# Values projected plainly and outputs turned two heads at a time, epsilon moved into the moments, shorter first quantisation, new order

### Which function is being tuned?

```python
# x is (16, 128, 128); in the stack HEADS = 8, DIM_HEAD = 64, WINDOW = 64
def _layernorm(x):      # (mean and variance over the last axis, eps 1e-5)
    ...
def _layer(x, wqkv, qs, ksc, wo, lg, lb, w1, b1, w2, b2):
    h = shift_token(x)                       # the upper 64 features moved by one token
    q, k, v = jnp.split(h @ wqkv, 3, axis=-1)
    q, k, v = (to_heads(q), to_heads(k), to_heads(v))
    q = l2norm(q) * qs
    k = l2norm(k) * ksc
    q, k = rotary_xpos(q, k)
    o = local_attention(q, k, v)             # softmax(q k^T + mask) v
    o = o.transpose(0, 2, 1, 3).reshape(b, n, INNER)
    x = x + o @ wo
    h = shift_token(x)
    mu, var = h.mean(-1, keepdims=True), h.var(-1, keepdims=True)
    h = (h - mu) / jnp.sqrt(var + 1e-05) * lg + lb
    a, g = jnp.split(h @ w1 + b1, 2, axis=-1)
    return x + (a * jax.nn.gelu(g, approximate=False)) @ w2 + b2

def act_quant(x):                            # on the normed input of the last block
    scale = 127.0 / jnp.clip(jnp.max(jnp.abs(x), axis=-1, keepdims=True), 1e-05)
    return jnp.clip(jnp.round(x * scale), -128, 127) / scale
```

### Which lines change?

- "vo" and the tile head_wvo go. "pv" is one product of the turned tokens with the plain value weights, 512 columns wide, for a batch and layer.
- A new step "oT" makes, for four heads of a batch, each head's output turned (64 features by 128 tokens): four products, two heads side by side in the upper and lower 64 output partitions. A copy of 128x256 on ScalarE or VectorE takes the result to SBUF.
- "wo" then needs two products of 128x128 for four heads instead of four, with the plain output weights, whose heads are reordered on the host (even heads first).
- The epsilon comes in as a third set of moments with no elements, placed at the start of the kernel; the instruction that added it goes, and GpSimd takes its power from the variance directly.
- In the first quantisation the reciprocal is taken of the largest centred magnitude before the deviation is known, the factor 127 is multiplied in by ScalarE beside it ("c127"), and 1/127 by the copy that follows the transpose.
- In the second layer the sum that the shifted half waits for is made first.
- ORDER and the choice of the engine for the copies (ON_VECTOR) are new all through; of ORDER only some lines are shown here.

```diff
-           "wqk0": 2 * INNER, "wvT": LAYERS * 4 * 128, "wo": LAYERS * 4 * 128, "w1": LAYERS * 2 * HID,
+           "wqk0": 2 * INNER, "wv": LAYERS * INNER, "wo": LAYERS * 4 * 128, "w1": LAYERS * 2 * HID,
...
+EVEN_FIRST = (0, 2, 4, 6, 1, 3, 5, 7)
...
         for t in range(4):
-            put("wvT", (4 * l + t) * 128, i["L0_ffn_wqkv"][l][:, 2 * INNER + 128 * t:2 * INNER + 128 * t + 128].T)
-            put("wo", (4 * l + t) * 128, i["L0_ffn_wo"][l, 128 * t:128 * t + 128])
+            put("wo", (4 * l + t) * 128, i["L0_ffn_wo"][l].reshape(HEADS, DH, D)[list(EVEN_FIRST[2 * t:2 * t + 2])].reshape(128, D))
+        put("wv", INNER * l, i["L0_ffn_wqkv"][l][:, 2 * INNER:].reshape(D, HEADS, DH)[:, list(EVEN_FIRST)].reshape(D, INNER))
...
 
 ORDER = """
...
-    warm.8 small coef warm.9 mask.0.0 agg.0 warm.10 vo.0 norm.0 agg.1 yT.0.0 magnitudes warm.11 pk.0.0 norm.1 pv.0.0.0
...
-    rot.0.1.1 rot.0.1.0 vo.1 add.0.1.1 scores.0.0 pv.0.1.1 sm.0.0.0 ss.0.1.0 kn.0.1 tq.0.1 sm.0.0.1 pv.0.1.0 mask.0.1
-    nm.0.0.0 tk.0.1 vg nm.0.0.1 scores.0.1 pT.0.0.0 mask.1.1 sm.0.1.0 sm.0.1.1 pT.0.0.1 nm.0.1.0 wo.0.0 pT.0.1.0
...
-    gu.1.0.2 ks hT.1.1 vr down.1.0 z_moments.0 gu.1.1.0 gu.1.1.1 gu.1.1.2 kw zn.0 down.1.1 z_moments.1 zT.0 hb.0.1 s1.0
...
+    scores.0.0 warm.12 rot.0.1.1 add.0.1.1 warm.13 sm.0.0.0 kn.0.1 sm.0.0.1 nm.0.0.0 warm.14 tk.0.1 pv.0.0 pT.0.0.0
+    scores.0.1 ss.0.1.0 nm.0.0.1 sm.0.1.0 pT.0.0.1 oT.0.0.0 sm.0.1.1 ks oT.0.0.1 nm.0.1.0 wo.0.0 qs nm.0.1.1 hm.0.0
...
+    gu.1.0.0 xn.1.1 gu.1.0.1 gu.1.0.2 hT.1.1 down.1.0 z_moments.0 gu.1.1.0 gu.1.1.1 gu.1.1.2 hb.1.0 zn.0 down.1.1
+    z_moments.1 zT.0 s1.0 s2.0 vs zn.1 zT.1 p1.0 vc.0 p1T.0 p2.0 a.0 s1.1 s2.1 p1.1 p2.1 mix.0 quant.0 warm.16 p1T.1
...
 """
...
-EITHER = ("nm", "pT", "pv", "tk", "tq", "vo", "add", "sm", "hqT", "hq", "kn")
+EITHER = ("nm", "pT", "pv", "tk", "tq", "oT", "add", "sm", "hqT", "hq", "kn")
 
 ON_VECTOR = {tuple([word.split(".")[0], *map(int, word.split(".")[1:])]) for word in """
-    add.1.1.1 hq.0.0 hq.1.0 hqT.0.0 hqT.0.1 hqT.1.1 kn.0.0 kn.0.1 nm.0.1.0 nm.1.0.1 nm.1.1.0 nm.1.1.1 pT.0.0.1 pT.1.0.1
-    sm.0.0.0 tk.0.1 tq.1.1
+    add.0.1.1 hq.1.0 hq.1.1 hqT.1.1 kn.0.1 kn.1.1 nm.0.0.1 oT.0.0.0 oT.0.0.1 oT.1.0.0 oT.1.0.1 oT.1.1.0 pT.0.0.1
+    pT.1.0.0 pT.1.0.1 pT.1.1.0 sm.1.1.1 tk.0.1 tk.1.1
 """.split()}
...
+        subtracted_ready = Signal(sem("mean_subtracted"), keys_of("mix"))
+        centred_ready = Signal(sem("centred_times_127_ready"), keys_of("mix"))
+        y1_ready = Signal(sem("attended_tokens_ready"), [(b,) for l, b in keys_of("wo") if l == LAYERS - 1])
...
             def search_deviations():
                 pool.wait_ge(svar_ready, 1)
-                pool.tensor_tensor(rstd[:, :], vareps[:, :], minus_half[:, 0:NB], ALU.pow).then_inc(srstd_ready, 1)
+                pool.tensor_tensor(rstd[:, :], meanvar[:, :, 1], minus_half[:, 0:NB], ALU.pow).then_inc(srstd_ready, 1)
 
             def deviations(name):
                 def deviation(*key):
                     a, b = CHUNKS[key[0]] if name in ("z_moments", "mix") else (key[-1], key[-1] + 1)
                     pool.wait_ge(*var_ready.after(name, *key))
-                    pool.tensor_tensor(rstd[:, a:b], vareps[:, a:b], minus_half[:, 0:b - a], ALU.pow).then_inc(rstd_ready.sem, 1)
+                    pool.tensor_tensor(rstd[:, a:b], meanvar[:, a:b, 1], minus_half[:, 0:b - a], ALU.pow).then_inc(rstd_ready.sem, 1)
                 return deviation
...
             def moments(src, batches):
 
                 for b in batches:
-                    last = dve.bn_stats(stats[:, b, :], src(b))
+                    last = dve.bn_stats(stats[:, b, 0:6], src(b))
                 last.then_inc(dsteps.sem, 1)
                 dve.wait_ge(*dsteps.next())
                 for b in batches:
                     last = dve.bn_aggr(meanvar[:, b, :], stats[:, b, :])
-                last.then_inc(dsteps.sem, 1)
-                dve.wait_ge(*dsteps.next())
-                a, b = batches[0], batches[-1] + 1
-                return dve.tensor_scalar(vareps[:, a:b], meanvar[:, a:b, 1], LN_EPS, None, ALU.add)
+                return last
 
             def normalise(src, dst, batches):
...
                 dve.wait_ge(*banks.full("wo", l, b))
                 u = banks.of("wo", l, b)[:, 0:128]
                 if l == LAYERS - 1:
+                    dve.wait_ge(*banks.taken("down", l - 1, b))
+                    dve.tensor_tensor(unshifted(l, b), u, y0[:, b, :], ALU.add).then_inc(y1_ready.sem, 1)
                     dve.wait_ge(*xs_ready.after(b))
-                    dve.tensor_tensor(xs[:, b, :], u, xs[:, b, :], ALU.add)
+                    dve.tensor_tensor(xs[:, b, :], u, xs[:, b, :], ALU.add).then_inc(*banks.frees("wo", l, b))
+                    return
                 dve.tensor_tensor(unshifted(l, b), u, y0[:, b, :], ALU.add).then_inc(*banks.frees("wo", l, b))
 
             def shifted_moments(l, b):
 
                 dve.wait_ge(*banks.taken("wo", l, b))
-                dve.bn_stats(half_stats[:, b, 0, :], y1[:, l, b, 0:DHALF])
+                dve.bn_stats(half_stats[:, b, 0:6], y1[:, l, b, 0:DHALF])
                 dve.wait_ge(*banks.full("hs", l, b))
-                dve.bn_stats(half_stats[:, b, 1, :], banks.of("hs", l, b)[:, 0:DHALF]).then_inc(dsteps.sem, 1)
+                dve.bn_stats(half_stats[:, b, 6:12], banks.of("hs", l, b)[:, 0:DHALF]).then_inc(dsteps.sem, 1)
                 dve.wait_ge(*dsteps.next())
-                dve.bn_aggr(meanvar[:, b, :], half_stats[:, b, :, :].rearrange("p n s -> p (n s)")).then_inc(dsteps.sem, 1)
-                dve.wait_ge(*dsteps.next())
-                dve.tensor_scalar(vareps[:, b:b + 1], meanvar[:, b:b + 1, 1], LN_EPS, None, ALU.add).then_inc(var_ready.sem, 1)
+                dve.bn_aggr(meanvar[:, b, :], half_stats[:, b, :]).then_inc(var_ready.sem, 1)
 
...
-            def values(l, b, g):
-                dve.wait_ge(*banks.full("pv", l, b, g))
-                dve.tensor_copy(vx[:, b, g, :, :].rearrange("p h d -> p (h d)"), banks.of("pv", l, b, g)[:, :]).then_inc(
-                    *banks.frees("pv", l, b, g))
-
-            def values_to_output(l):
-                for g in range(2):
-                    dve.wait_ge(*banks.full("vo", l, g))
-                    dve.tensor_copy(head_wvo[:, l, g, :], banks.of("vo", l, g)[:, :]).then_inc(*banks.frees("vo", l, g))
-
+            def values(l, b):
+                dve.wait_ge(*banks.full("pv", l, b))
+                dve.tensor_copy(v[:, b, :, :, :].rearrange("p s a d -> p (s a d)"), banks.of("pv", l, b)[:, :]).then_inc(
+                    *banks.frees("pv", l, b))
+
+            def outputs_turned(l, b, s):
+                dve.wait_ge(*banks.full("oT", l, b, s))
+                dve.tensor_copy(out_turned[:, b, s, :, :].rearrange("p q i -> p (q i)"), banks.of("oT", l, b, s)[:, 0:256]).then_inc(
+                    *banks.frees("oT", l, b, s))
 
...
                     dsteps.sem, 1)
                 dve.wait_ge(*dsteps.next())
                 moments(lambda b: x3[:, b, :], batches_of(c)).then_inc(var_ready.sem, 1)
+                dve.wait_ge(*var_ready.after("mix", c))
                 for n in batches_of(c):
                     last = dve.tensor_scalar(centred[:, n, :], x3[:, n, :], meanvar[:, n, 0:1], None, ALU.subtract)
-                last.then_inc(dsteps.sem, 1)
+                last.then_inc(subtracted_ready.sem, 1)
+                dve.wait_ge(*subtracted_ready.after(c))
+                dve.tensor_reduce(amax[:, 0, a:b], centred[:, a:b, :], AX.X, ALU.max, apply_absolute_value=True).then_inc(
+                    dsteps.sem, 1)
                 dve.wait_ge(*dsteps.next())
-                dve.tensor_reduce(amax[:, 0, a:b], centred[:, a:b, :], AX.X, ALU.max, apply_absolute_value=True).then_inc(
-                    absmax_ready.sem, 1)
+                dve.reciprocal(amax[:, 1, a:b], amax[:, 0, a:b]).then_inc(absmax_ready.sem, 1)
 
             def quantised_tokens(c):
 
                 dve.wait_ge(*absmax_ready.after(c))
                 dve.wait_ge(*rstd_ready.after("mix", c))
                 for b in batches_of(c):
-                    last = dve.tensor_scalar(amax[:, 2, b:b + 1], amax[:, 0, b:b + 1], rstd[:, b:b + 1], 1e-5, ALU.mult, ALU.max)
+                    dve.tensor_scalar(amax[:, 2, b:b + 1], rstd[:, b:b + 1], 1e5, amax[:, 1, b:b + 1], ALU.mult, ALU.min)
+                    last = dve.tensor_scalar(amax[:, 3, b:b + 1], amax[:, 0, b:b + 1], rstd[:, b:b + 1], 1e-5, ALU.mult, ALU.max)
                 last.then_inc(dsteps.sem, 1)
                 dve.wait_ge(*dsteps.next())
-                a, b = CHUNKS[c]
-                dve.reciprocal(amax[:, 1, a:b], amax[:, 2, a:b]).then_inc(dsteps.sem, 1)
-                dve.wait_ge(*dsteps.next())
+                dve.wait_ge(*centred_ready.after(c))
                 for b in batches_of(c):
-                    dve.tensor_scalar(amax[:, 3, b:b + 1], amax[:, 2, b:b + 1], 1.0 / 127.0, None, ALU.mult)
```

(122 more changed lines are left out.)

24 lines of the change are left out of this document (12 added, 12 removed).

### What did one profiled run look like?

One profiled execution on the slowest core, in us unless ns is written; L12 is line 12 of the kernel. 1 busy time (PEld: TensorE's weight loads), 2 busy tenths in 40 slices (PEclk: granted clock), 3 DMA queues, 4 the chain that ended last, 5 costly groups with the idle time before them and its releaser, 6 DMA issues.

```text
span 105.7 us, 2015 instructions; the slowest of 8 cores (105.0 to 105.7 us)
## 1 busy us (share of the span) xinstructions
PE 95.8 (91%) x624; PEld 67.6 (64%) x624; DVE 80.0 (76%) x272; ACT 60.0 (57%) x171; POOL 38.2 (36%) x55
## 2 busy tenths in 40 slices
PE   6999999899999999889999998599579989999980
PEld 2386467545774687677636576499468868766740
DVE  3326877699999596899979979997857756887481
ACT  0520120577669997856565999395376674353440
POOL 5320000328988807020298839504822200220000
PEclk9999999999999999999999999999999999999999
DMA  2989999994000000000000000000000000000001
GB/s 57 139 229 316 338 259 298 311 342 188 0 0 0 9 0 0 0 0 0 0 6 0 0 3 3 0 0 6 0 0 1 0 0 9 0 0 0 0 3 50
DMA packets 2828, 6.78 MB, mean 64 GB/s; under 512 B 353, under 2 KB 1661, under 8 KB 2561
## 3 DMA queue, kind: packets, MB, share of 16 engines
q1 hardware_dynamic: 2076, 5.78, 18.4%
q10 hardware_dynamic: 741, 0.87, 3.3%
HBM read 6.52 MB, written 0.13 MB: 63 GB/s over the span
## 4 chain that ended last, share of the span: by engine, by line
PE 45%; DVE 29%; ACT 17%; issue 5%; POOL 1%; DVEq 0%; ACTq 0%
ACT prob L1208 10%; PE bank L1762 5%; PE bank L1353 4%; PE bank L1354 4%; DVE ssq L891 3%; PE bank L1568 3%; DVE t_cos L904 3%; DVE t_sin L905 2%; PE bank L1559 2%; DVE xn L967 2%; PE bank L1497 2%; PE bank L1537 2%; DVE gel L974 2%; PE bank L1611 2%; PE bank L1602 1%
## 5 line engine op out<-in xcount | busy, mean ns | idle before, releaser
L672 POOL TENSOR_TENSOR rstd<-vareps,minus_half 128x1 f32<-128x1 f32 x10 | 5.9, 589 | 38.5 <-DVE vareps L738 29.4
L678 POOL TENSOR_TENSOR rnorm<-ssqc,minus_half 128x8 f32<-128x8 f32 x8 | 13.9, 1739 | 9.4 <-DVE ssqc L893 9.2
L1208 ACT ACTIVATE prob<-bank,nmax,rnorm 128x128 f32<-128x128 f32 x32 | 14.2, 463 | 1.7 <-DVE nmax L934 1.7
L1353 PE MATMUL bank<-zeros 128*128 128x512 bf16 x20 | 9.1, 455 | 1.0 <-DVE zeros L1142 1.0
L1578 PE MATMUL bank<-vx,probT 128*128 128x128 f32 x64 | 8.6, 282 | 1.1 <-DVE probT L1006 1.1
L1354 PE MATMUL bank<-zeros 128*128 128x512 bf16 x20 | 9.1, 455 | 0.0
L1578 PEld LDWEIGHTS bank<-vx,probT 128*128 128x128 f32 x64 | 7.7, 191 | 1.7 <-issue 1.3
L1497 PE MATMUL bank<-wqk_weights,yT 128*128 128x512 f32 x16 | 8.2, 606 | 0.3 <-ACT yT L1178 0.3
L1568 PE MATMUL bank<-head_wvo,yT 128*128 128x512 f32 x16 | 8.3, 599 | 0.0
L1602 PE MATMUL bank<-hT,w_weights 128*128 128x128 f32 (+1 forms) x48 | 6.4, 280 | 0.5 <-ACT hT L1223 0.5
L696 POOL TENSOR_TENSOR prob<-prob,rinv 128x256 f32<-128x256 f32 x8 | 4.8, 611 | 5.6 <-DVE rinv L942 5.6
(11 more groups left out here) (281 smaller groups left out, 237.4 us busy)
## 6 DMA issues: line engine op xcount, KB each, us to landing
wqk_weights<-weights_in SPq DMA_DIRECT2D x1, 1536.0 KB, 18.0
wvT_weights<-weights_in SPq DMA_DIRECT2D x1, 1024.0 KB, 11.5
tap_w<-rows_in SPq DMA_DIRECT2D x1, 768.0 KB, 12.3
w_weights<-weights_in SPq DMA_DIRECT2D x1, 682.0 KB, 15.0
wqk_weights<-weights_in SPq DMA_DIRECT2D x1, 512.0 KB, 9.3
q<-weights_in SPq DMA_DIRECT2D x2, 256.0 KB, 11.6
cst<-constants_in ACTq DMA_DIRECT2D x1, 320.0 KB, 8.5
cst<-constants_in ACTq DMA_DIRECT2D x1, 256.5 KB, 6.9
```

The costliest lines, as they stand in the source:

```text
L678: pool.tensor_tensor(rnorm[:, b, heads], ssqc[:, b, heads, 0], minus_half[:, :], ALU.pow).then_inc(rnorm_ready.sem, 1)
L1208: last = act.activation(prob[:, b, s, h, :], banks.of("sim", l, b, s)[:, h * 128:h * 128 + 128], ACT.Exp, bias=nmax[:, b, n:n + 1], scale= ...
L1353: pe.matmul(u[:, :], zeros[:, :], zeros[:, :].unsqueeze(1).to_broadcast([128, 4, 128]), start=True, stop=True).then_inc(*banks.fills("warm ...
```

### How fast was the old version?

| | |
|---|---|
| time, median of 3 (lowest to highest) | 107.64 us (107.58 to 107.99) |
| the profiled execution's own time | 107.45 us |
| span of the slowest core in it | 105.7 us |
| TensorE busy | 95.8 us, 91% |
| weight loads busy | 67.6 us |
| VectorE busy | 80.0 us, 76% |
| ScalarE busy | 60.0 us, 57% |
| GpSimd busy | 38.2 us, 36% |
| chain that ended last, by engine | TensorE 45%, VectorE 29%, ScalarE 17%, issue 5%, GpSimd 1% |
| granted TensorE clock, slowest core | 1.0 of full |

### What was expected?

Attention bound by a chain from TensorE to ScalarE's exponentials and back, set by TensorE's queue from 27.7 to 30.7 us. Terms -2.1, -0.5, +1.2, -0.8, -0.3 sum to -2.5, giving 105.1 us, range 103.2 to 107.1.

### What happened to the run time?

Faster: a run takes 1.5% less time than it did.

The changed kernel takes 106.22 us (median of 9 runs, 105.58 to 107.22) against 107.64 us before; the ratio is 0.985, with a 95% interval of 0.981 to 0.990. It is faster, by 1.4 us of the 2.5 us forecast, and inside the range.

The account below looks back on a forecast made before the run.

Parts of the forecast that it names:

- the 2.5 us forecast: Whole kernel: the sum of the forecast's terms, -2.5 us, with an uncertainty of 1.5 for the new order.
- the smaller TensorE work ahead of the exponentials: Stack's attention: about 10.8 us of TensorE work taken away, net 2.2 to 6.2 us less busy; less counts on the chain.
- two groups of products leave the stretch ahead of layer 0's first exponential: First layer: the second layer's "vo" (1.09 us) and one value product (1.05 us) leave ahead of the exponentials: -2.1.
- one value product less in layer 1: Second layer: one later value product is worth about -0.5, since ScalarE follows closely.
- the half-array products run at the pace of "vo" or, if not side by side, of "wo": Turned outputs' 32 products given back, twice as many instructions: 4.6 us side by side, 8.6 us one after the other.
- a copy and two more products behind the last half of a batch: Last half of a batch: products, a copy and two more products cost +0.6 in each of two layers, +1.2.
- the epsilon instruction leaves five places and the quantisation loses two short steps: Chain: epsilon leaves five places at 0.17 each, -0.8; quantisation loses steps of 0.17 and 0.15, -0.3.
- the new order counts as nothing: Whole kernel: the new order of work is counted as zero, with an uncertainty of 1.5.

Follow-up runs that it names:

- its opening filled: Changed kernel with the opening of the kernel before (context's transform first, three more products with zeros than the changed opening), against the kernel before: 105.62 us, ratio 0.979.

### Why the forecast held in its direction and was wrong in its steps

The main cause of the measured gain (0.985, interval 0.981 to 0.990) is not the smaller TensorE work ahead of the exponentials, on which the forecast rested, but that two VectorE instructions of the chain no longer meet a long product on GpSimd (a collision: the VectorE instruction ends only with GpSimd's). The new order and the new choice of engines, which the forecast had counted as nothing, brought that about. In the kernel before, the scaled maximum of the scores took 1.25 us (0.16 us elsewhere) and a half of the normed tokens 1.40 us (0.30 us elsewhere), each until a 1.27 us product of the convolution's tap weights ended. With that product alone cut from 512 to 8 columns the kernel before took 105.54 us instead of 107.74 us, 2.2 us less. In its trace 1.1 us came out of the exponentials of layer 1 and 1.0 us out of the way from there to the turned norm, and every other stretch stayed the same within 0.1 us. In the changed kernel neither instruction is held up: the first is made in another form (four instructions, 0.58 us together), which is the choice of engines, and the second takes 0.30 us, with no such product beside it. With every other part of the change in the old order and with the old choice of engines the kernel took 111.47 us, and the first collision was there again.

That these 2.2 us are about the whole difference between the two kernels where the clock stays up (105.62 us for the changed one with its opening filled) is partly chance: the other parts of the change gain and lose up to 1.5 us at single stretches and add up to nearly nothing. The changed kernel with the two collisions put back was not tried, nor the order without the choice of engines. That the time fell and lay inside the forecast's range came of a gain that stood in no term of its sum, and that is luck.

The steps of the forecast, one by one:

- That two groups of products leave the stretch ahead of layer 0's first exponential, for -2.1 us. Wrong by 1.8 us. The products did go, and the three groups of products fell from 19.2 to 14.4 us. But from the first turned tokens to the first exponential layer 0 took 11.3 us instead of 11.6. The chain showed TensorE there, but VectorE was busy for 4.9 of the 5 us from 25 to 30 us and stood right behind it. I read what was on the chain and not what would be once it was gone.
- That one value product less in layer 1 is worth -0.5 us. The stretch ahead of that layer's exponentials grew by 1.4 us instead.
- That the half-array products run at the pace of "vo" or, if not side by side, of "wo". They ran side by side, 64 instructions in 5.2 us, near the lower bound of 4.6 us. By the Trainium skill ("TensorE: Matmul & The Clock Gate", Part 3), products on different tiles of the array run concurrently, and the output's start partition sets the column tile; the trace agrees, with 81 ns for each half-array instruction against 159 ns for a full one.
- That a copy and two more products behind the last half of a batch cost 1.2 us in two layers. Not additive. In the old order the plain values alone cost 2 us on a core with full clock, 1.7 of them in layer 0: the second batch's probabilities were turned 0.9 us later, behind a product that waited for the new copies, the copy and products themselves took 0.3 us, and a 1.28 us table load, now behind the new copies, held the turned norm for 0.5 us. In the new order the stretch behind layer 1's last exponential is 4.9 us with the new values and 5.0 us with the old: no cost.
- That the epsilon instruction leaves five places and the quantisation loses two short steps, -1.1 us. Oversized. Both, with the early sum, were worth 0.4 us (111.84 to 111.47 us in the old order), read mostly near the quantisation; in layer 0 the copy of the turned norm waited for ScalarE, so a shorter way on VectorE gave nothing.
- That the new order counts as nothing. Wrong by the most: with the choice of engines it was worth 5.3 us to the changed set of steps, part of it through the clock. The two drawn-out instructions could be seen in the chain ahead of the forecast, as a VectorE step of 1.26 us on 128x4 elements and one of 1.32 us on 128x64, and were not looked into.
- The clock was in no step. The new opening leaves TensorE idle for 1.8 us between 5 and 16 us, and in eight of nine runs the slowest core was one with a mean granted clock of 0.978 to 0.982; in the traced one it fell to half (1.2 GHz) behind that opening. With the old opening put back no core had under 0.992 and the kernel took 105.62 us: the fall costs 0.6 us of the 2.1 us that were there.

Where the rest went: in layer 1 the exponentials shrank by 2.4 us, of which 1.1 us is the first collision. The other 1.3 us go with the second batch's norms. In the kernel before (core 5), GpSimd had them ready at 65.3 us, 1.0 us after the first batch's last exponential, and ScalarE stood idle for 1.7 us; in the changed kernel (core 0) they were ready at 63.0 us, 2.6 us ahead of it, and ScalarE went on at once. Against it stand 1.4 us more from the turned tokens to the first of those exponentials, where the chain of the changed kernel passes through the sums of squares and rotations of VectorE from 55.7 us to 61.9 us. So work may have moved from behind the first exponential to ahead of it, with little gained. Behind the last exponential the changed kernel takes 4.9 us where the kernel before with the short product takes 3.4 us; the old values in the new order take 5.0 us there, so this loss belongs to the new order and choice of engines. All this is read from the traces, and none of it was tried alone.

Neither part pays without the other: the new values in the old order took 111.84 us, the old values in the new order 112.22 us, the two together 106.22 us. Both cross-overs had steps placed by hand, so they show how strongly order and steps depend on each other, not the exact worth of either.

On the collisions themselves, the Trainium skill ("SBUF — State Buffer", § Who interferes with whom) says that VectorE with two inputs from SBUF while GpSimd reads SBUF, or in one of its two-port modes, and GpSimd lock each other out for a whole instruction, and that the one that issues first wins. The traces agree: a VectorE instruction with two such inputs that started 0.04 us behind the product lasted until its end (1.25 us), and four with one tensor input each ran beside such a product in 0.58 us. The rule on who issues first is borne out in the changed kernel: with GpSimd's sum 0.11 us later than VectorE's 128x8 instruction that instruction took 0.17 us, with the sum 0.11 us earlier 1.19 us.

### What carries over to other kernels?

Before a forecast, compare the length of each instruction on the chain with the shortest of its own kind; a 128x4 instruction of 1.25 us, where 0.16 us is usual, deserves a look at what the other engines do beside it, and it may be worth as much as the change at hand (two such instructions were worth 2.2 us here). Taking work from TensorE is worth only what the next engine leaves free. A new order can open gaps on TensorE and cost clock: look at the granted clock of each core, not of one. When a change comes with a new order, try the order and the steps crosswise before crediting either.

### What did the runs show of the hardware?

- Less work on GpSimd made a kernel slower: with three products cut from 1.27 us to 0.20 us it took 106.93 us instead of 105.62 us. A GpSimd instruction started 0.14 us sooner and held VectorE for 0.3 us, and the next VectorE instruction of that kind, 0.2 us late, then met a longer one and took 1.19 us instead of 0.17 us.
- A tensor-scalar instruction of VectorE on only 128x8 elements was held up by GpSimd (1.19 us for 0.17 us), so small size doesn't protect it.
- The granted clock differed between cores that ran the same program in the same execution: idle time of 2.0 us between 5 and 16 us left one core at full clock, while another with 1.8 us of it fell to 0.50 in the stretch from 16 to 18 us and to 0.70 in the next.
